# Audio tower with sixteen experts on one core: one-hot rows sooner, list products ahead of the down products, one semaphore for each half of a gather

### What does this kernel compute?

```python
capacity = math.ceil(n / E * TOP_K)                  # 1000
topk_score, topk_ids = jax.lax.top_k(scores.T, capacity)
xg = x[topk_ids]
gate = jax.nn.silu(jnp.einsum('ecd,efd->ecf', xg, Wg))
up = jnp.einsum('ecd,efd->ecf', xg, Wu)
out = jnp.einsum('ecf,edf->ecd', gate * up, Wd)
out = out * topk_score[..., None]
y = jnp.zeros((n, d), x.dtype).at[topk_ids.reshape(-1)].add(out.reshape(-1, d))
shared = jax.nn.silu(hidden_states @ Ws_g.T) * (hidden_states @ Ws_u.T) @ Ws_d.T
return y + shared
```

### What does the change do?

The one-hot steps for `e+2` follow the units 2, 4, 6 and 8 of a turn (counted from 0) instead of 4, 6, 8 and 10. The list products come directly after the twelfth unit, ahead of the first transposes and down products, instead of behind the last of them; `list_out` moves from the end of the turn to the first down pair on VectorE, behind the first rows and weights of `e+1` and ahead of the scaling of the first pair. The semaphore of the gather becomes two, one for each four of its eight indirect DMAs; the transposes of a half wait for that half, and the others that waited for all eight wait for both.

```diff
--- before.py
+++ after.py
@@ -1076,7 +1076,7 @@
         l_st = sem("l_st")
         ig_ld = sem("ig_ld")
         is_ld = sem("is_ld")
-        gat = sem("gat")
+        gat = [sem(f"gat{i}") for i in range(2)]
         t_mm = sem("e_t_mm")
         t_ev = sem("e_t_ev")
         sc_ev = sem("sc_ev")
@@ -1172,7 +1172,8 @@
 
             def body(e, more, lists):
                 if more:
-                    wait(sp, gat, 16 * CAP_T * (e + 1))
+                    for half in range(2):
+                        wait(sp, gat[half], 16 * HT * (e + 1))
                     load_idx(idxg, ig_ld, e + 1)
 
                 apart(sp, (c_ld, 80), (l_st, 16 * (e + 1)), (sca, 16 * CAP_T * e))
@@ -1196,7 +1197,7 @@
                 apart(pool, (c_ld, 80), (ig_ld, 16 * (e + 1)), (t_mm, TR * e), (sc_ev, e))
                 for t in range(CAP_T):
                     g.indirect_dma_start(xg[:, t], None, xs_d[:, :], bass.IndirectOffsetOnAxis(idxg[:, t:t + 1], 0),
-                                         bounds_check=last).then_inc(gat, 16)
+                                         bounds_check=last).then_inc(gat[t // HT], 16)
 
             gather(0)
             for i in range(2):
@@ -1361,7 +1362,8 @@
                 v.tensor_tensor(wsp[half, i, 1 + k], wraw[half, i, k], wsp[half, i, 2 * k].bitcast(F32), ALU.subtract).then_inc(w_lo, 1)
 
             def scores_in(e):
-                dve.wait_ge(gat, 16 * CAP_T * (e + 1))
+                for half in range(2):
+                    dve.wait_ge(gat[half], 16 * HT * (e + 1))
                 wait(dve, y_ev, DN * e)
                 v.tensor_copy(gsc[:], xg[:, :, bass.ds(2 * 128 + e, 1)].rearrange("p t n -> p (t n)")).then_inc(sc_ev, 1)
 
@@ -1475,12 +1477,14 @@
                     wait(dve, d_mm, DN * e)
                     m, half = n % ME, n // ME
                     v.tensor_tensor(hT[:, m, half * HALF:(half + 1) * HALF], sg[:, n % 2], ups[n % 2][:], ALU.mult).then_inc(h_ev, 1)
-                    if lists and n >= UNITS - 2 * HOT and n % 2 == 0:
-                        one_hots(e + 2, (n - UNITS + 2 * HOT) // 2)
+                    if lists and 0 < n <= 2 * HOT and n % 2 == 0:
+                        one_hots(e + 2, n // 2 - 1)
                 for j in range(DN):
                     if more:
                         rows_in(e + 1, j)
                         weights_low(e + 1, j)
+                    if j == 0 and lists:
+                        list_out(e + 2)
                     if j == 0:
                         dve.wait_ge(sc_ev, e + 1)
                         wait(dve, sca, 16 * CAP_T * e)
@@ -1492,8 +1496,6 @@
                 if more:
                     dve.wait_ge(y_ev, DN * (e + 1))
                     scores_in(e + 1)
-                if lists:
-                    list_out(e + 2)
 
             turns(dve, body)
 
@@ -1518,8 +1520,8 @@
 
             def rows_T(e, j):
                 k, half = j % 2, j // 2
-                if j == 0:
-                    pe.wait_ge(gat, 16 * CAP_T * (e + 1))
+                if k == 0:
+                    pe.wait_ge(gat[half], 16 * HT * (e + 1))
                 wait(pe, t_ev, TR * e + j)
                 for t in range(HT):
                     ins = nc.tensor.transpose(tps[:, t], xg[:, half * HT + t, k * 128:(k + 1) * 128], ident[0:TP, 0:TP])
@@ -1601,6 +1603,8 @@
                         for k, (wk, xp, xk) in enumerate(PARTS):
                             ins = m_(ps[n % 2][:], wsp[:, i, wk, m * 128:(m + 1) * 128], xsp[:, xp, xk, half * HALF:(half + 1) * HALF], start=k == 0, stop=k == 4)
                         ins.then_inc(gu_mm, 1)
+                if lists:
+                    list_mm(e + 2)
                 pe.wait_ge(wd_ld, 16 * (e + 1))
                 for j in range(DN):
                     if more:
@@ -1613,8 +1617,6 @@
                         for m in range(ME):
                             ins = m_(dps[j % 2][:, i], hT[:, m, t * TP:(t + 1) * TP], wd[:, m], start=m == 0, stop=m == ME - 1)
                     ins.then_inc(d_mm, 1)
-                if lists:
-                    list_mm(e + 2)
 
             turns(pe, body)
 
```

### Where does the old version spend its time?

How to read it: one execution, slowest core, us unless ns; L and a number is a source line. 1 busy time by engine, 2 the same in 40 slices (tenths; PEclk the granted TensorE clock), 3 DMA queues, 4 the chain that set the end, 5 groups by cost and what they waited for, 6 DMA issues and landing times. The chain is left out here.

```text
span 2080.1 us, 46488 instructions
## 1 busy us (share of the span) xinstructions
PE 1912.6 (92%) x13428; PEld 1634.6 (79%) x13428; DVE 1364.8 (66%) x3748; ACT 1070.9 (51%) x2588; POOL 704.5 (34%) x587
## 2 busy tenths in 40 slices
PE   2899999999999999999958899799999999999997
PEld 2688888888888888888847787688888888888886
DVE  2577878878878878878746777455555555555531
ACT  2687787887887887887732221222222222222221
POOL 0122222222222222212210002266666665566663
PEclk9999999999999999999979999899999999999999
DMA  5666666666766666666636333244454554444451
GB/s 154 167 164 174 186 172 173 188 170 172 191 168 172 193 166 175 188 167 178 189 89 164 98 99 90 64 81 82 82 93 83 99 99 83 79 78 81 81 95 19
DMA packets 318048, 272.95 MB, mean 131 GB/s; under 512 B 80732, under 2 KB 305326, under 8 KB 317998
## 3 DMA queue, kind: packets, MB, share of 16 engines
q1 hardware_dynamic: 238878, 235.53, 42.1%
q0 software_dynamic: 70656, 30.65, 10.2%
q10 hardware_dynamic: 8464, 6.15, 0.9%
HBM read 151.25 MB, written 120.54 MB: 131 GB/s over the span
## 5 line engine op out<-in xcount | busy, mean ns | idle before, releaser
L1211 POOL DMA_INDIRECT out<-ff_y,ff_idxs x128 | 261.8, 2045 | 232.7 <-DVE ff_y L1490 175.0
L1266 ACT ACTIVATE ff_sg<-ffp_g 128x500 f32<-128x500 f32 x192 | 113.0, 589 | 384.5 <-PE ffp_g L1602 384.5
L1198 POOL DMA_INDIRECT ff_xg<-xs_d,ff_idxg x128 | 206.3, 1612 | 284.4 <-issue 269.4
L524 ACT ACTIVATE sb_prob<-sb_ssb,sb_mx 125x250 f32<-125x250 f32 x512 | 253.3, 499 | 61.0 <-DVE sb_rinv L614 33.1
L1614 PE MATMUL ffp_d<-ff_wd,ff_wide 128*125 128x192 f32 x1536 | 261.2, 327 | 7.7 <-DVE ff_wide L1477 6.7
L1477 DVE TENSOR_TENSOR ff_wide<-ff_sg,ffp_u 128x500 f32<-128x500 f32 x192 | 129.4, 674 | 207.9 <-PE ffp_u L1602 207.9
L1602 PE MATMUL ffp_g<-ff_xsp,ff_wsp 128*128 128x500 f32 x960 | 250.8, 391 | 7.6 <-issue 6.0
L1614 PEld LDWEIGHTS ffp_d<-ff_wd,ff_wide 128*125 128x125 f32 x1536 | 247.8, 188 | 11.2 <-issue 9.1
L1602 PE MATMUL ffp_u<-ff_xsp,ff_wsp 128*128 128x500 f32 x960 | 250.1, 390 | 0.0
L1602 PEld LDWEIGHTS ffp_g<-ff_xsp,ff_wsp 128*128 128x128 f32 x960 | 180.1, 189 | 45.3 <-issue 9.5
L822 PE MATMUL ps_qps<-sb_hsp,sb_wsp 128*128 128x250 f32 x1280 | 184.5, 291 | 32.0 <-DVE sb_hsp L728 22.8
(11 more groups left out here) (190 smaller groups left out, 3528.0 us busy)
## 6 DMA issues: line engine op xcount, KB each, us to landing
bias_d<-sb_rsb SPq DMA_DIRECT2D x256, 219.6 KB
sb_bsk<-bias_d SPq DMA_DIRECT2D x256, 218.8 KB
hx_d<-sb_hx SPq DMA_DIRECT2D x32, 336.0 KB
sb_hxl<-hx_d SPq DMA_DIRECT2D x32, 336.0 KB
ff_wd<-WdT SPq DMA_DIRECT2D x16, 576.0 KB, 5.0
xs_d<-sb_xs SPq DMA_DIRECT2D x32, 238.0 KB
bias_d<-sb_rsb SPq DMA_DIRECT2D x256, 25.5 KB
sb_bsk<-bias_d SPq DMA_DIRECT2D x256, 25.4 KB
```

What stands on the lines that cost most here:

```text
L524: a.activation(prob[:, s % 2, t], ssb[:, s % 2, t], ACT.Exp, bias=mx[:, s % 2, t:t + 1], scale=-1.0, accum_out=rs[:, t, s:s + 1]).then_inc ...
L1198: g.indirect_dma_start(xg[:, t], None, xs_d[:, :], bass.IndirectOffsetOnAxis(idxg[:, t:t + 1], 0), bounds_check=last).then_inc(gat, 16)
L1211: g.indirect_dma_start(out_d[:, :], bass.IndirectOffsetOnAxis(idxs[:, t:t + 1], 0), y[:, t], None, bounds_check=last, compute_op=ALU.add). ...
```

### How long did it take before?

| what | value |
| --- | --- |
| median of the timed runs | 2087.18 us |
| the profiled execution: its own time, its span | 2081.72 us, 2080.1 us |
| TensorE busy, over the span | 1912.6 us (92%) |
| VectorE, ScalarE, GpSimd busy | 66%, 51%, 34% |
| granted clock of TensorE, mean | 0.985 |

### What was predicted before the run?

TensorE was taken to bound fourteen of sixteen expert turns: 7.2 + 5.8 = 13.0 us of waits and about 4 of 6.0 us of issue go, 17 us, from 2087.2 to 2070 us, range 2064 to 2079.

### What happened to the run time?

Run time went down by 1.4%.

The kernel after the change takes 2054.17 us (median of four runs, 2052.84 to 2060.42), beside 2085.73 us for the kernel before in the same comparison: a ratio of 0.9856, 95% interval 0.9833 to 0.988. That is 31.6 us faster; forecast were 17 us, 2070 us, with 2064 as the lower bound. The profiled execution took 2052.84 us, its span is 2051.2 us.

A forecast was written before the change was run, and what follows sets the result against it.

The forecast's parts named there:

- each mechanism named: In the expert turns: list products fill TensorE's idle stretch, gather and gated product come earlier, issue partly shrinks; 17 us together.
- the waits in the loop go in full: TensorE, 1350 to 2050 us: waits before transposes (7.2 us) and before down products (5.8 us) vanish, 13.0 us.
- The issue behind the list products: At the end of a turn, before the gate products: 0.46 us shrinks in part, about 4 of 6.0 us in all.
- The fall of the granted clock: TensorE's clock falls in three 50 us stretches, each costing about 8 us, giving 2094 us; chance of slower 0.02.
- The gather became early: On GpSimd: the list is stored before down products end, so 3.60 us idle ahead of the gather's first piece goes.

### Why the change gained almost twice what was forecast

The kernel became 31.6 us faster, where 17 us had been forecast. The direction and each mechanism named were right: TensorE bound the expert turns, its waits went, and no clock was lost. What failed was the sum. It counted only the idle time that TensorE's matmul rows show from 1350 us on, 13 us of waits and 4 of 6 us of issue. It was too small by 5.8 us ahead of the loop, which it left out; by 2.0 us of issue, which went in full; and by 5.7 us in the loop that the matmul rows do not show as idle. With 0.3 us of the waits that stayed, 17 becomes the 30.2 us read from the traces.

**The main cause.** 20.2 of the 30 us went in the stretch between a turn's first down products and the next turn's gate products, 1.47 us in most turns of the loop, and that is the list products (64 small matmuls that make the list of tokens of a later expert) leaving the place behind the down products. With them alone put back there the time in the loop rose by 17.8 us, of 24.4 us that the change had taken off it, and the kernel took 2073.97 us in place of 2054.17. The kernel without that move, with the earlier one-hot steps and the half waits alone, gained the other 6.6 us there. Ahead of the down products the list products cost 0.1 to 0.2 us a turn, because TensorE waits there for the last gated product anyway (from gate to down products it is 28.62 us with them there and 28.43 with them at the end, but with them there the first down group is 0.09 us shorter); in the middle of the down products, where it waits for nothing, 0.86 us; at the end of the turn 1.38 us; the other 0.09 of the 1.47 us is the first down group (from the first down products to the second, 4.42 us for 4.33), longer wherever a wait stands ahead of it.

**The prediction that the waits in the loop go in full (13.0 us, 0.93 us a turn)** was right: of the 13.0 us only 0.3 is left, in the turn of expert 14 outside the loop. But the two waits stood side by side. With the waits by halves put alone into the kernel before, the wait for gathered rows vanished, the wait for the gated product grew from 5.8 to 14.6 us, and the loop took as long as before (704.84 us for 704.59). It took the one-hot rows two units sooner: with only that part taken back, the list products wait 0.9 us a turn for them and the loop is 13.2 us longer than after the whole change.

**The step that failed in the loop** was the sum taken from TensorE's matmul rows, 13.0 us of waits and about 4 of 6.0 us of issue; the loop gave 24.4 us. Two terms were mis-sized. The issue behind the list products was expected to shrink only in part, by 4 us, and it went in full, 6.0 us. And the matmul rows show 19.8 us of idle time before and 1.1 after, a difference of 18.7, where the loop gained 24.4. The ends of matmuls are modelled, and a drawn end can cover idle time: gate and up products in a row start 1.13 us apart, yet each is drawn 1.30 us long, so up to 0.17 us of a wait behind one is drawn as busy.

Start times have no such tail. The end of a turn in the kernel before, with two of its gate and up products, and then in the kernel after:

```profile
1830.10 4.07 PE L1614 MATMUL ffp_d<-ff_wd,ff_wide 128*125 128x192 f32 x24
1834.10 0.69 PE L1516 MATMUL ffp_kl<-ff_val,ff_one_hi 125*32 125x64 bf16 x64
...
1837.62 1.29 PE L1602 MATMUL ffp_g<-ff_xsp,ff_wsp 128*128 128x500 f32 x5
1838.75 1.30 PE L1602 MATMUL ffp_u<-ff_xsp,ff_wsp 128*128 128x500 f32 x5
```

```profile
1807.35 4.07 PE L1618 MATMUL ffp_d<-ff_wd,ff_wide 128*125 128x192 f32 x24
1811.12 1.42 PE L1604 MATMUL ffp_g<-ff_xsp,ff_wsp 128*128 128x500 f32 x5
```

The list products start 4.00 us after the last down group, and with the list products gone the gate products start 3.77 us after it: 0.23 us in each of 14 turns, 3.2 us, of which the matmul rows show nothing. The first down group is 0.09 us longer behind a wait, 1.2 us in 14 turns. The other 1.3 of the 5.7 us lie between the gate and the down products, where the drawn end of the last up product covers a part of the wait; that share is an estimate, the difference of these numbers.

The rows of the weight loads show more of it. The waits on that side of TensorE, 1350 to 2050 us, in the kernel before:

```profile
PEld ffp_tp L1525 <- DMA ff_xg<-xs_d,ff_idxg: 10.6, 8, 1.4
PEld ffp_d L1614 <- issue: 9.1, 11, 1.3
PEld ffp_g L1602 <- issue: 7.6, 14, 0.7
PEld ffp_kl L1516 <- issue: 3.2, 14, 0.2
PEld ffp_d L1614 <- DVE ff_wide L1477: 0.6, 1, 0.6
```

The same in the kernel after:

```profile
PEld ffp_kl L1518 <- issue: 4.6, 13, 0.4
PEld ffp_tp L1527 <- issue: 2.1, 13, 0.2
PEld ffp_d L1618 <- issue: 1.2, 1, 1.2
PEld ffp_d L1618 <- DVE ff_wide L1479: 0.6, 1, 0.6
```

They sum to 31.1 us before and 8.5 after, a difference of 22.6 us, nearer to the 24.4 measured than 18.7. The 3.2 us ahead of the list products stand there in a row of their own. But these rows are no measure of the gain either. The row for the list products is larger after the change, 4.6 us. And with the list products in the middle of the down products the loop took 11.4 us more than after the change, where the weight-load rows grow by 6.9 us and the matmul rows by 7.5.

**The step left out** was the stretch ahead of the loop, 5.8 us. The sum counted from 1350 us on, and the wait of 4.04 us before the first transposes of expert 0 ends at 1304. It is one wait of all the gathers of expert 0, with nothing else to run. With a single wait for all eight put back, this stretch was 50.03 us again, for 44.46 with halves and 50.21 before, and the loop did not change. The start of the transposes came 4.1 us sooner, the wait itself; from there to the fourth of the gate and up products it took 1.4 us less, and that fits the clock. During the wait the granted clock had dropped to 0.50 of full speed, 1.2 GHz. From its shares in short stretches it was at the lower level from about 1302.3 to 1319.3 us before and from about 1303.5 to 1313.8 us after (estimates).

**The fall of the granted clock**, which the prediction named as the strongest way to end slower, did not come: in the 50 us stretches from 1350 to 2000 us the granted clock is 1.00, and it is 0.90 in the one from 1300, where it had been 0.83.

**The gather became early, as forecast.** GpSimd's idle time ahead of it fell from 2.6 to 3.6 us in all turns of the loop but the first to 0.3 to 0.5 us. The gather itself took 14.5 to 15.8 us in the 13 turns of the loop before and either 14.4 to 14.5 us (five turns) or 16.8 to 17.0 (eight turns) after, 15.3 and 16.0 us in the mean, so that it gave back 0.6 us of its lead. It still lands before TensorE asks: with one wait for all eight the loop took 680.49 us, 0.3 more than with halves.

What stays open: why 64 short products cost 0.52 us more at the end of a turn than in the middle of the down products. In the turns outside the loop and at its exit the end of the turn cost 1.1 to 1.2 us instead of 1.47, so the jump of the loop may be a part of it; no run separates it further. The 0.17 to 0.19 us by which the stretch from gate to down is longer with the list products in it is not taken apart either.

### What carries over to other kernels?

When TensorE bounds a stretch, look for a batch of short products that can move to where it waits for another engine anyway: the same 64 products cost 1.38 us a turn at the end, 0.86 us amid long products and 0.1 to 0.2 us in the wait. Idle time read from TensorE's matmul rows is a lower bound here, and that of its weight loads was no full measure either; compare the start times of the same groups with and without the piece, which gave the 1.38 us. A wait named in the list is worth its length only if nothing else ends at the same time, and a single wait ahead of a loop can be a good part of a gain, 5.8 of 30.2 us here, so the sum must not begin at the loop.

### What did the runs show of the hardware?

**A piece of the gather that starts inside a one-hot product of VectorE ends only after it.** In the loops of both kernels a piece takes 1.28 to 1.35 us on GpSimd, save for those that start inside a 2.28 us one-hot product: they end 1.15 to 1.22 us after the end of that product. A piece that starts together with the product, or ahead of it, is not held up, nor is the one that starts at 1786.73, inside a gated product of 0.67 us (1.29 us). Three rows of GpSimd and the three of VectorE that they meet, kernel after:

```profile
1773.59 2.28 DVE L1328 TENSOR_TENSOR ff_one_hi<-ff_hi_all,ff_iota 125x2048 bf16<-125x2048 f32 x1
1773.69 3.39 POOL L1199 DMA_INDIRECT ff_xg<-xs_d,ff_idxg  x1 [0.38 <-issue]
...
1778.15 2.28 DVE L1330 TENSOR_TENSOR ff_one_lo<-ff_lo_all,ff_iota 125x2048 bf16<-125x2048 f32 x1
1779.01 2.58 POOL L1199 DMA_INDIRECT ff_xg<-xs_d,ff_idxg  x1 [0.30 <-issue]
...
1787.21 2.28 DVE L1335 TENSOR_TENSOR ff_val<-ff_one_lo,ff_tile 125x2048 bf16<-125x2048 bf16 x1
...
1788.32 2.34 POOL L1199 DMA_INDIRECT ff_xg<-xs_d,ff_idxg  x1 [0.30 <-issue]
```

1775.87 plus 1.21 is 1777.08; 1780.43 plus 1.16 is 1781.59; 1789.49 plus 1.17 is 1790.66. This accounts for the two lengths of the gather: in eight turns after the change it met three such products (16.8 to 17.0 us), in the other five two (14.4 to 14.5 us), as in every turn before. It cost nothing here, as the gather had that much room, and no run was made to isolate it. The Trainium skill's page "SBUF — State Buffer", section "Who interferes with whom", says that an operation with both inputs in SBUF contends with GpSimd's reads through a pair of ports that the two engines share, and tells of a probe in which this kind of operation did not stall a DMA. The first fits these rows, the second does not.

**The clock after a pause.** The granted clock fell from 1.00 to 0.50 while TensorE ran nothing (before: 0.64 between 1302 and 1303 us, inside the wait of 4.04 us) or only short transposes with idle time between them (after: 0.77 between 1303 and 1304). It was still 0.50 between 1306 and 1311 us in both kernels, and after the change it was 1.00 in the 5 us that begin 5.5 us behind the start of the gate products. The Trainium skill's page "TensorE: Matmul & The Clock Gate", section "What's actually happening", describes the lower level as the default that activity releases; the rows agree, and a stretch between the two levels (0.64, 0.67, 0.72, 0.77) is one in which it changed.
